# First tile table from five groups instead of six, and chain pieces one tile later on three engines

### Which function is being tuned?

```python
x = x + attention(layernorm(x))          # causal, one head of 64
h = layernorm(x)
top_w, top_idx = top_k(h @ gate_w, 2); top_w = softmax(top_w)
y_e = gelu(h @ w1[e] + b1[e]) @ w2[e] + b2[e]      # 128 -> 512 -> 128
x = x + sum over the two experts of top_w * y_e
```

### Which lines change?

EARLY falls from NG - 2 = 6 to 5, and with it N1 from 40 to 32. The parts of the first table are 1.2 steps apart, not 0.8, and now follow group 4's back part. On the engines with delays of their own (`late` is not empty), every piece that is no tile and stands later than the last output evacuation moves one tile further. X2T of group 7 stands 2.5 behind NORM2, not 1.6; its scatters are 1.5 apart, not 2.0. SyncE waits for three groups' scatters on one semaphore and two on the other, and issues the pad stores ahead of tile 29's load.

```diff
@@ -44,7 +44,7 @@
     ROUNDS = -(-MAXT // UN)
     LAST = MAXT - (ROUNDS - 1) * UN
     TABLE = ROUNDS * UN
-    EARLY = NG - 2
+    EARLY = NG - 3
     N1 = (EARLY * GQ * TOP - E * (P - 1)) // P // UN * UN
     AHEAD = 3
     FAR = 1 << 20
@@ -80,7 +80,7 @@
     PACE, XT_GAP, MX_GAP, LN1_LEAD, NORM1_GAP, MR_GAP, AS_GAP, OE_EARLY = 0.58, 0.0, 0.0, 8.09, 1.06, 1.0, 0.62, 0.5
     BACK = (("OP", 0), ("OP", 1), ("LN2", 0), ("NORM2", 0), ("X2T", 0), ("LG", 0), ("RT", 0), ("RK", 0))
     BACK_GAPS, SC_GAP, SC_PACE = (0.85, 0.88, 0.97, 1.0, 1.87, 1.56, 1.0, 1.95), 0.75, 1.42
-    LAST_GAPS, LAST_SC = (2.2, 1.0, 1.0, 2.0, 1.6, 2.0, 2.0, 1.0), 2.0
+    LAST_GAPS, LAST_SC, LAST_LATE = (2.2, 1.0, 1.0, 2.0, 2.5, 2.0, 2.0, 1.0), 1.5, 1.0
     TABLE_PARTS = 4
     EARLIEST = -1.2
 
@@ -117,7 +117,7 @@
             timed.append((end, 2, (part, G, n)))
         timed += [(end + SC_GAP + (LAST_SC if G == NG - 1 else SC_PACE) * t, 2, ("SC", G, t)) for t in range(GT)]
         if G == EARLY - 1:
-            timed += [(end + 0.8 + 0.8 * n, 3, ("C1" if n == 0 else "T1", G, n)) for n in range(TABLE_PARTS)]
+            timed += [(end + 0.8 + 1.2 * n, 3, ("C1" if n == 0 else "T1", G, n)) for n in range(TABLE_PARTS)]
     timed += [(end + 2 + 1.5 * n, 3, ("CN" if n == 0 else "T2", NG - 1, n)) for n in range(TABLE_PARTS)]
     timed += [(FIRST_STEP[NG] + LAG + 0.5 + m, 4, ("B", NG - 1, m)) for m in range(-AHEAD, MAXT)]
 
@@ -127,6 +127,8 @@
         res, bank_time = [], -99
         for t, k, part in sorted(timed, key=lambda t: t[:2]):
             at = t + late.get(part[0], 0)
+            if late and part[0] != "B" and t > FIRST_STEP[NG] + LAG - 0.5:
+                at += LAST_LATE
             if part[0] in READERS:
                 at = bank_time = max(at, bank_time)
             res.append((at, k, len(res), part))
@@ -356,9 +358,9 @@
 
             sp.wait_ge(table_ready, 1)
             for i in range(2):
-                sp.wait_ge(sent[i], 16 * TOP * GT * (EARLY // 2))
+                sp.wait_ge(sent[i], 16 * TOP * GT * ((EARLY + 1 - i) // 2))
             for k in range(MAXT):
-                if k == N1 - UN:
+                if k == N1 - 3:
                     sp.wait_ge(pad_at_ready, 1)
                     _, pads = nc.values_load_multi_w_load_instructions(
                         pad_at[0:1, 0:E], engines=[mybir.EngineType.SP], min_val=0, max_val=E * REGION - P,
```

### What did one profiled run look like?

One profiled execution on the slowest core, in us unless ns is written; L12 is line 12 of the kernel. 1 busy time (PEld: TensorE's weight loads), 2 busy tenths in 40 slices (PEclk: granted clock), 3 DMA queues, 4 the chain that ended last, 5 costly groups with the idle time before them and its releaser, 6 DMA issues.

```text
span 381.2 us, 7823 instructions
## 1 busy us (share of the span) xinstructions
PE 318.6 (84%) x2110; PEld 245.5 (64%) x2110; DVE 237.0 (62%) x908; ACT 163.7 (43%) x443; POOL 162.6 (43%) x191
## 2 busy tenths in 40 slices
PE   2977889979888998999974896998989999999700
PEld 1544546555544655655533896997989999999700
DVE  6744767877744784874664474577646656666553
ACT  2234335335443344434422535344545556666400
POOL 5200111656607111727561683577545554555500
PEclk9989999999999999999998999899999999999965
DMA  4990000000001000101012122122342222222679
GB/s 114 316 315 2 0 0 3 29 31 28 29 2 49 7 2 2 43 14 42 31 35 63 50 67 69 49 67 80 94 111 63 71 67 71 62 78 73 177 199 292
DMA packets 39035, 27.62 MB, mean 72 GB/s; under 512 B 4703, under 2 KB 35778, under 8 KB 38994
## 3 DMA queue, kind: packets, MB, share of 16 engines
q1 hardware_dynamic: 30450, 16.56, 16.4%
q0 software_dynamic: 4320, 8.47, 6.6%
q10 hardware_dynamic: 4224, 2.10, 1.8%
HBM read 15.95 MB, written 11.61 MB: 72 GB/s over the span
## 4 chain that ended last, share of the span: by engine, by line
PE 65%; DVE 11%; issue 7%; DMA 5%; POOL 3%; ACT 3%; SPq 3%; DVEq 0%; POOLq 0%; ACTq 0%
PE pv L904 15%; PE st L891 14%; PE pv L868 10%; PE wk L922 5%; PE wk L937 4%; PE st L960 3%; PE st L961 3%; PE st L878 2%; POOL dispatched_rows L454 2%; DMA xn<-expert_results 2%; DMA expert_results<-y_ring,xg 2%; PE wk L987 1%; DVE stats L573 1%; PE wk L976 1%; PE wk L916 1%
## 5 line engine op out<-in xcount | busy, mean ns | idle before, releaser
L547 ACT ACTIVATE hT<-st,b1T 128x128 f32<-128x128 f32 x284 | 81.3, 367 | 65.5 <-PE st L891 65.2
L463 POOL DMA_INDIRECT expert_results<-y_ring,xg x71 | 70.1, 987 | 60.2 <-DVE y_ring L607 53.2
L454 POOL DMA_INDIRECT dispatched_rows<-rows,slot x64 | 63.4, 990 | 56.2 <-DVE slot L746 39.7
L891 PE MATMUL st<-xgT,w_st 128*128 128x128 f32 x568 | 76.7, 279 | 2.8 <-ACT hT L547 1.6
L904 PE MATMUL pv<-w_sb,hT 128*128 x568 | 76.8, 279 | 0.0
L891 PEld LDWEIGHTS st<-xgT,w_st 128*128 128x128 f32 x568 | 70.6, 195 | 3.3 <-DVE w_st L597 3.1
L868 PE MATMUL pv<-prob,V 128*65 128x512 f32 (+3 forms) x160 | 72.4, 534 | 0.0
L514 ACT ACTIVATE prob<-st 128x512 f32<-128x512 f32 (+1 forms) x80 | 42.6, 532 | 69.2 <-PE st L961 40.0
L904 PEld LDWEIGHTS pv<-w_sb,hT 128*128 128x128 f32 x568 | 69.7, 194 | 1.2 <-issue 0.3
L651 DVE TENSOR_REDUCE mpart<-wk 128x1 f32<-128x512 f32 (+2 forms) x80 | 46.1, 605 | 14.9 <-PE wk L940 8.4
L604 DVE TENSOR_TENSOR y_ring<-pv,b_all 128x128 f32<-128x128 f32 x71 | 20.6, 290 | 39.2 <-PE pv L904 39.0
(11 more groups left out here) (161 smaller groups left out, 361.6 us busy)
## 6 DMA issues: line engine op xcount, KB each, us to landing
xg<-dispatched_rows SPq DMA_DIRECT2D x71, 65.0 KB
w_sb<-in_L_ffn_w_dram SPq DMA_DIRECT2D x16, 256.0 KB, 6.0
xs_<-in_L_attn_x_dram SPq DMA_DIRECT2D x8, 256.0 KB, 4.6
out_dram<-xs_ ACTq DMA_DIRECT2D x8, 256.0 KB, 4.9
expert_results<-y_ring,xg POOLq DMA_INDIRECT x71
dispatched_rows<-rows,slot POOLq DMA_INDIRECT x64
xn<-expert_results SPq DMA_DIRECT2D x4, 256.0 KB, 4.9
rows<-expert_results SPq DMA_DIRECT2D x4, 256.0 KB, 5.2
```

The source lines that it names most:

```text
L454: g.indirect_dma_start(out=disp, out_offset=bass.IndirectOffsetOnAxis(ap=slot[:, r, k, n:n + 1], axis=0), in_=rows[:, r, n, k, :], in_offs ...
L463: g.indirect_dma_start(out=ys, out_offset=bass.IndirectOffsetOnAxis(ap=goes_to[:, n % UN], axis=0), in_=y[:, n % UN, :], in_offset=None, b ...
L547: ins = a.activation(hT[:, k % HR, c * P:(c + 1) * P], h_ps[half][:, i * P:(i + 1) * P], ACT.Gelu, bias=b1T[:, bass.ds(e * FC + c, 1)])
L891: ins = t_.matmul(h_ps[half][:, i * P:(i + 1) * P], w1_st[:, k % WR, c * P:(c + 1) * P], xgT[:, k % XR], start=True, stop=True)
```

### How long did it take before?

| | |
|---|---|
| median of 3 | 380.35 us (379.75 to 388.91) |
| the profiled execution: its time / its span | 382.95 us / 381.2 us |
| busy: TensorE, VectorE, ScalarE, GpSimd | 318.6, 237.0, 163.7, 162.6 us |
| TensorE busy in 200 to 210, 230 to 240, 300 to 320 us | 4.27, 8.01, 20.00 us |
| granted clock in the same three stretches | 0.83, 0.90, 1.00 |
| last scatter of group 4, of group 5 issued at | 181.27, 199.16 us |
| last expert product | 360 us |

### What did the forecast say?

TensorE was taken to bound the tile loop at about 1.9 us a tile once running freely. 380.35 - 4.7 (first rows) - 6 (chain waits) - 2.5 (clock) + 3 (given back) = 370.15; predicted 370.0 us, range 365.5 to 376.0.

### Did it help?

The kernel now needs 1.1% less time.

Over 20 executions of each, the changed kernel has a median of 380.56 us (375.25 to 387.97), the kernel before 383.09 us (379.75 to 389.70). Some executions of either kernel run a few per cent longer at a lower clock; the ratio, taken over the others, is 0.9886, with a 95% interval of 0.9842 to 0.9930: 1.1% faster, or 4.3 us of 380.35, which is within 2% of the kernel before. The forecast was 370.0 us, with 365.5 to 376.0 as its range.

A forecast was written before the change was run, and what follows sets the result against it.

The forecast's parts named there:

- The 4.7 us wait for the first rows should go nearly whole: Before the first tiles: first table and row loads need only groups 0 to 4, so TensorE's 4.7 us wait nearly vanishes.
- Of 7.7 us of chain waits I expect about 6 back: VectorE and ScalarE copy the next tile's weights and rows before chain pieces; of 4.9, 1.6 and 1.2 us, about 6 return.
- about 2.5 us: TensorE's granted clock, 0.83 and 0.90 in two stretches, stays near 1.0 with fewer pauses, gaining about 2.5 us.
- GpSimd falls some 6 us behind: Group 7's closer scatters and result stores overfill GpSimd's queue, some 6 us late, partly within the eight row buffers' slack.
- 3 us net: Given back: GpSimd's delay and pad stores before tile 29's load make two waits, 4 to 5 us together; old wait 1.6.
- the unfavourable case: GpSimd's queue and pad stores hold tiles 28 to 32 by 9 us, the clock falls again: 377 us; chance within 2%: 0.24.

The follow-up runs named there:

- chain part alone: Changed kernel with the four table and pad-store lines put back, leaving later chain pieces, later X2T and closer scatters of group 7; ratio 0.9888 to the kernel before.
- table part alone: Kernel before with only EARLY at NG - 3, the table pieces 1.2 steps apart and the matching scatter wait on SyncE; ratio 0.9976 to the kernel before.

### Why was the prediction wrong?

The change was forecast to take 10.2 us off. It took 4.3 us by the ratio, and 3.05 us by marks between one and the same attention step and the last tile. The main cause of the gain is that the pieces of the last groups' chain stand one tile later on VectorE, ScalarE and GpSimd: alone, but with the other two edits to group 7 (its transpose X2T later, its scatters closer together), this gave the ratio 0.9888 to the kernel before, the whole change gave 0.9886, and the early table alone 0.9976, which is no difference. The shortfall by marks, some 7 us, has two causes of about the same size. The pause ahead of the first tiles did not go (2.3 us short at the start, and 1.1 us more lost behind it at the lower clock), and the gain of the later chain pieces with their clock was put 3.3 us too high.

- **"The 4.7 us wait for the first rows should go nearly whole": this step failed.** The rows were there, and TensorE transposed tile 0 at once. It then idled 3.83 us for VectorE to copy that tile, because VectorE stood in group 6's chain (best experts, a power from GpSimd, routing weights) until 196.5 us, and then took 1.03 us to read the table. In the kernel before, the same chain had ended so late that VectorE had waited only 1.17 us for TensorE ahead of its copy of tile 0. With the first tile's copies put ahead of that chain, tile 0 came 3.10 us sooner than in the changed kernel and the end 2.27 us sooner (ratio to before 0.9757). The wait that the profile names last was one of two nearly equal ones, and I took its length for the gain.
- **A gain that I had not seen** stands for 1.9 us of the 2.40 us that the start did bring: the table's pieces left VectorE's queue ahead of group 6's normalized rows, for which TensorE had waited 1.9 us. That wait is there in the kernel before and with the chain part alone (0.18 us gained up to tile 0), and gone in the changed kernel and with the table part alone (2.39 us gained).
- **"Of 7.7 us of chain waits I expect about 6 back", and "about 2.5 us" by the clock: both together too large, 8.5 us against 3.9 to 5.2.** With the chain part alone, the stretch from tile 0 to 22 fell by 5.18 us. TensorE's listed waits in it fell from 6.5 to 3.8 us. Some 1.7 us more are clock: at tile 10 the kernel before ran two groups of eight matmuls in 2.07 and 1.78 us, which take 1.06 us each at full clock; with the chain part alone the clock was 1.00 in the whole stretch. In the whole change the stretch fell by only 3.89 us, mostly since tile 1 came 1.06 us later at the lower clock that followed the pause. Waits for VectorE's copy stay: six of 0.45 to 1.01 us, each behind a piece of group 7's chain or of the second table. I read them as the length of those pieces, and not only as VectorE standing before a product that comes later. That is argued from the timeline and not shown: the run with the copy on ScalarE slowed every tile from 1.90 to 2.22 us.
- **The clock at the start** went the other way: 0.76 in the 6 us behind the pause in the kernel before, 0.50 in the 6 us behind it in the changed kernel. The pause had not gone, so the low clock had not either.
- **"GpSimd falls some 6 us behind", and "3 us net" given back: right in size, less so in its parts.** Tile 18's result store went out 6.7 us late, tile 29's load stood behind the eight pad stores, and tiles 22 to 30 took 3.15 us more. The two new waits were 2.75 and 0.88 us, not 4 to 5 together; the rest lies in smaller gaps around them. With the pad stores two at a time ahead of the loads of tiles 26 to 29, 1.23 us of the 3.15 came back and the wait at tile 29 fell from 2.75 to 0.42 us, while the one for tile 26's rows, behind the late store, grew from 0.88 to 1.63 us. With the chain part alone, where the pad stores stood at tile 32 as before, 1.98 us were given back all the same, at a wait of 1.17 us for tile 26's rows.

So of four terms (-4.7, -6, -2.5, +3) the last held. In place of the first stand 2.40 us, 1.9 of them from elsewhere; in place of the second and third together 3.89 us. The early table earned nothing: alone it gained 2.39 us up to tile 0 and lost 1.16 us up to tile 22 and 2.84 us up to tile 30, where the pad stores stood ahead of tile 29's load and the clock fell behind the wait of 3.1 us.

The time is near the 377 us of the unfavourable case that the forecast named, but not for its reason. That case wanted 9 us lost at tiles 28 to 32 and a clock that falls there. Only 3.15 us were lost, and the clock behind that wait stayed at 1.00.

### What carries over to other kernels?

Before a wait is counted as a gain, look up how long the next engine in that place had itself been ready. What it had waited for the stalled engine (here 1.17 us) is a first bound on what taking that one wait away can bring. Where an in-order engine serves both the end of one stage and the start of the next, an earlier input does little until the new stage's first pieces stand ahead of the old stage's last ones in that engine's own order. And a block of small transfers that must be issued once (here eight pad stores, 4.6 us) is better spread between the loads: two at a time took about 1 us off the end here.

### What was not expected of the hardware?

A pause of TensorE of 3.83 us at 194.5 us was followed by at least 6 us at a granted clock of 0.50 (200 to 206 us), in which TensorE was busy for 5.24 us. Behind a pause of 4.69 us in the kernel before, the clock was 0.76 (204.5 to 210.5 us). A much shorter one there, 1.46 us, was followed by a clock of 0.57 (237.8 to 241.8 us):

```profile
237.82 0.30 PE L878 MATMUL st<-ident,xg 128*128 128x128 f32 x1 [1.46 <-DVE xgT L591]
238.09 2.07 PE L904 MATMUL pv<-w_sb,hT 128*128 x8
239.95 1.78 PE L891 MATMUL st<-xgT,w_st 128*128 128x128 f32 x8
```

With the table part alone, the same place has a pause of the same 1.46 us, and the clock stayed at 1.00 (234.8 to 240.8 us):

```profile
234.87 0.30 PE L878 MATMUL st<-ident,xg 128*128 128x128 f32 x1 [1.46 <-DVE xgT L591]
235.13 1.15 PE L904 MATMUL pv<-w_sb,hT 128*128 x8
```

The length of a pause alone did not tell what it cost in clock.

Ahead of the tiles the traces differ too: from the 10th to the 67th exponential took 126.5 us before and 126.4 us after, 128.0 us with the table part alone and 129.6 us with the chain part alone, though attention differs in none of them but for a few pieces' places. The granted clock over 30 to 150 us was 1.00 in the first two, 0.99 with the table part alone and 0.97 with the chain part alone. Two traces of one execution each can so differ by 3 us ahead of the change, which is why the marks start behind it.
